# Group-norm statistics over half the columns on all 128 partitions, and a statistics pass whose matrix products are all 64 columns wide

## The chip, the cores and the metric

The kernel runs on the 8 cores of one Trainium2 chip. Each core works by itself; the time is the device time of the slowest core in microseconds (us). TensorE (PE in the profile) multiplies matrices out of SBUF into PSUM, VectorE (DVE), ScalarE (ACT) and GpSimd (POOL) compute on rows, SyncE (SP) issues the transfers.

## The reference

Four layers are applied to x of shape 32 x 192 x 64 x 64, each as `x = x + layer(gn(x))`, where `gn` is a group norm with 32 groups. The change touches the first layer only:

```
h = relu(gn(x))
y = depthwise 3x3 convolution of h, dilation 2, padding 2
z = pointwise 192x192 product of y
out = x + (z - mean(z)) * rsqrt(var(z) + 1e-5) * gamma + beta     # mean and var over all 32 images
```

The batch-norm mean and variance need z of all 32 images. Every core therefore makes y for the whole batch, but not z: the moments of z follow from the sum of y and from the 192 x 192 matrix of products y y^T (the Gram matrix).

## The kernel before

`convolution_layer` has two parts. The first is the statistics pass. It runs over 256 steps: 16 pairs of images, and for each pair 16 chunks of 12 channels (`STEPS`, `CHUNK`). A step works on a buffer `patches[:, s % 7]` that holds 2 images x 12 channels x 64 columns on 128 partitions, 768 KB, which SP fetches when the convolution seven steps earlier has ended (L207 to L211). One group of the group norm is 6 channels of an image, so that a step has four groups ("2 images x 2 jobs"). Two steps make a "double", which shares one round of the small scale arithmetic. The passage of a step over the engines:

- DVE, `see` (L405 to L418): four `bn_stats` over 64 partitions x 384 elements (the other 64 partitions repeat the same pixels shifted), then four `bn_aggr` into `mv`. This runs four steps ahead (`LEAD`).
- POOL (L242, L244): squares the mean and adds the variance; PE, `mix` (L332): one product with the 128 x 128 matrix `mean_mix` spreads the average over all partitions, once a double; DVE, `copy_mixed` (L424, L425) copies it out; POOL (L248 to L259): variance, clamp, power -0.5 (`rstd`) and `shift`, in five steps that follow one another.
- ACT (L273): four activations make relu(rstd * x + shift) in place, 128 x 384 each; they wait for `scaled`, the end of the POOL chain.
- PE, `convolution` (L302): 24 products of a 128 x 64 Toeplitz matrix with 128 x 64 columns. Image 0 goes to the PSUM partitions 0 to 63, image 1 to 64 to 127, in turns. In fp32 each product is two MATMUL records with a weight load (LDWEIGHTS) each, so 48 records.
- DVE (L446) and ACT (L279) each copy half of the result into `y`, 128 x 384.
- PE, `gram` (L319 to L324), from the 17th step on: the Gram products of the pair before, four slots a step. A slot has one product with 128 weight columns and 129 moving columns (L319, two records) and two corner products with 64 weight columns (L323, L324, two records each).

The order on every engine is written out by hand; PE runs `convolution(s)`, `gram(s)`, and after every odd step `mix`. After 256 steps PE has 16 `gram` steps with no convolution beside them; then comes a short tail for mean and variance. The second part (`turn`, `pointwise`) makes z for the core's own 4 images, and after it come three more layers that are unchanged.

Three PE phases are called C (convolution), G (L319) and K (the corner products L323, L324) below, and M is the `mix`.

Of the kernel before, what the change touches and what calls it, by code (L numbers as in the profile page):

```python
# [8 lines left out]
P = 128  # L9
# [87 lines left out]
def convolution_layer(nc, x, chunks, x_own, par, x_out, raw_out, pairs=ALL_PAIRS, own=PAIRS):  # L97
# [14 lines left out]
    SETS = IMAGES * JOBS  # L112
    PATCHES = TOKENS // 64
    BUFFERS = 7
    BANKS = 4
    LEAD = 4
# [3 lines left out]
    WIDTH = GROUP * PATCHES  # L120
    COLS = TILES * P

    with ExitStack() as ctx:
        sb, ps, sem = makers(nc, ctx, "stat_")
        patches = sb("patches", [P, BUFFERS, IMAGES, CHUNK, PATCHES])
# [3 lines left out]
        raw = sb("raw", [64, 2, SETS, 6])  # L129
        mv = sb("mv", [P, 2, 2 * SETS, 2])  # L130
        group = sb("group", [P, 2 * SETS, 2])
        minus_mean = sb("minus_mean", [P, 2 * SETS])
        var = sb("var", [P, 2 * SETS])
        sq = sb("sq", [P, 2 * SETS])
        rstd = sb("rstd", [P, 2, 2 * SETS])
        shift = sb("shift", [P, 2, 2 * SETS])
# [10 lines left out]
        raw_x = sb("raw_x", [P, own, TILES, 8, 6])  # L147

# [5 lines left out]
                 [spare[:, 0:TOKENS], y_before[:, 0:TOKENS], y_before[:, TOKENS:2 * TOKENS]]]  # L154
        at = TOKENS
# [3 lines left out]
        at += 384  # L159
        turned_ab, turned_bc = (spare[:, at + 1024 * n:at + 1024 * n + 1024].rearrange("p (k n) -> p k n", k=2) for n in range(2))  # L160
# [3 lines left out]
        CORNER = 256  # L164
        mix_ps = ps("mix_ps", [P, 512])
# [4 lines left out]
        seen, aggregated, squared, mixed, copied = (sem(n) for n in ("seen", "aggregated", "squared", "mixed", "copied"))  # L170
        scale_steps, scaled, normalised = sem("scale_steps"), sem("scaled"), sem("normalised")
# [17 lines left out]
        def evacuate(s, j):  # L189

            c = CHUNK * (s % CHUNKS) + GROUP * j
            return (y[:, s // CHUNKS % 2, :, c:c + GROUP].rearrange("p n c -> p c n"),
                    conv_ps[:, (JOBS * s + j) % BANKS, 0:WIDTH].rearrange("p (c n) -> p c n", n=PATCHES))

# [4 lines left out]

        @block.sync  # L200
        def _(sp):
            for s in range(BUFFERS):
                sp.dma_start(patches[:, s], chunks[s // CHUNKS, s % CHUNKS]).then_inc(patches_in[s], 16)
# [3 lines left out]
            for s in range(BUFFERS, STEPS):  # L207

                sp.wait_ge(conv_made, JOBS * (s - BUFFERS + 1))
                sp.dma_start(patches[:, s % BUFFERS], chunks[s // CHUNKS, s % CHUNKS])\  # L210
# [11 lines left out]
            for t in (1, 2):  # L222

                sp.wait_ge(turned, -(-t * TOKENS // (PER * (CH + 1))))
                load_own(1, t)
# [9 lines left out]
        def _(pool):  # L235
            pool.wait_ge(prepared, 1)
            for d in range(DOUBLES):
# [16 lines left out]
                if d >= 2:  # L254

                    pool.wait_ge(normalised, 2 * d - 2)
# [1819 lines left out]
```

## Time and profile before

| | us |
|---|---|
| median of 3 runs (2683.11 to 2689.76) | 2686.48 |
| the profiled execution | 2695.63 |
| its span, first to last instruction, slowest core (core 0) | 2693.8 |
| spans of the 8 cores | 2668.4 to 2693.8 |
| PE busy in the whole span | 1993.1 (74%) |
| DVE busy | 2107.2 (78%) |
| ACT busy | 1626.9 (60%) |
| POOL busy | 401.4 (15%) |
| data moved by the core's DMA engines | 379.84 MB |

All rows are of core 0. The statistics pass fills the first 936 us: up to 38 us nothing is convolved, from 38 to 91 us C runs alone, from 91 to 908 us C and G/K run in turns, from 908 to 936 us G/K run alone. A time "idle before" is that of an engine that had nothing to do; a record's duration is longer than the distance between two starts, since matmuls are pipelined, so phases are measured from start to start.

### The profile page before, as it was taken

Reading aid. Unit: us, or ns where it says so; the run is one execution under the profiler, and the core shown is the slowest. Engines: PE = TensorE matmul, PEld = TensorE weight load, DVE = VectorE, ACT = ScalarE, POOL = GpSimd, SP = SyncE. Lnnn points to the kernel's source line nnn. Section 1 sums busy time; section 2 is a strip of 40 time slices with the busy share of each in tenths; the row PEclk is TensorE's granted clock in tenths of the full one; section 3 lists DMA queues with packets and bytes.
Section 4 is the critical chain, followed back from the end, with each engine's and each line's share of the span. In section 5 each row is a group of like instructions: output and inputs, shape, how many; then the busy total and the mean of one; then the engine's idle time right before and its main releaser. Section 6 shows DMA issues by size and latency. Waiting matters only on the chain. (4 is left out here: it accounts for less than half of the span.)

```text
span 2693.8 us, 62835 instructions; the slowest of 8 cores (2668.4 to 2693.8 us)
## 1 busy us (share of the span) xinstructions
PE 1993.1 (74%) x26252; PEld 1429.2 (53%) x26252; DVE 2107.2 (78%) x4484; ACT 1626.9 (60%) x2493; POOL 401.4 (15%) x915
## 2 busy tenths in 40 slices
PE   3899999999999999558584646444676563875765
PEld 2899999999999855357272211121211121255553
DVE  5888989999999347564844999998999999665554
ACT  4988999999999422144340666555657565525432
POOL 2443444444444100010000000000000000000000
PEclk9889999999999989788686867776888786988777
DMA  8766666666666512530445000121121214760135
GB/s 271 235 218 224 235 235 237 237 238 237 235 237 235 183 63 94 163 101 1 152 165 177 0 22 13 59 77 52 35 71 66 75 50 147 250 190 1 59 129 164
DMA packets 117163, 379.84 MB, mean 141 GB/s; under 512 B 10256, under 2 KB 23184, under 8 KB 114064
## 3 DMA queue, kind: packets, MB, share of 16 engines
q1 hardware_dynamic: 109968, 363.24, 40.2%
q10 hardware_dynamic: 6912, 12.59, 1.2%
q8 instruction: 207, 3.39, 0.5%
q14 instruction: 76, 0.62, 0.1%
HBM read 312.44 MB, written 63.36 MB: 140 GB/s over the span
## 5 line engine op out<-in xcount | busy, mean ns | idle before, releaser
L273 ACT ACTIVATE stat_patches<-stat_patches,stat_shift,stat_rstd 128x384 f32<-128x384 f32 x1024 | 635.3, 692 | 88.0 <-POOL stat_shift L259 87.7
L412 DVE BATCH_NORM_STATS2 stat_raw<-stat_patches 64x6 f32<-64x384 f32 x1024 | 489.6, 535 | 24.5 <-DMA stat_patches<-patches 24.4
L302 PE MATMUL stat_conv_ps<-stat_patches,held 128*64 128x64 f32 x12288 | 420.8, 226 | 7.8 <-ACT stat_patches L273 4.0
L302 PEld LDWEIGHTS stat_conv_ps<-stat_patches,held 128*64 128x64 f32 x12288 | 391.0, 141 | 13.3 <-ACT stat_patches L273 5.0
L319 PE MATMUL stat_gram_ps<-stat_y 128*128 128x129 f32 x2048 | 301.5, 291 | 0.0
L319 PEld LDWEIGHTS stat_gram_ps<-stat_y 128*128 128x128 f32 x2048 | 252.0, 193 | 17.7
L1468 ACT ACTIVATE wkv_own<-wkv_gap,wkv_col 128x512 f32<-128x512 f32 x96 | 69.2, 721 | 264.5 <-DVE wkv_gap L1711 259.0
L279 ACT ACTIVATE stat_y<-stat_conv_ps 128x384 f32<-128x384 f32 x256 | 218.3, 853 | 12.4 <-PE stat_conv_ps L302 11.8
L446 DVE COPY stat_y<-stat_conv_ps 128x384 f32<-128x384 f32 x256 | 211.1, 825 | 7.4 <-PE stat_conv_ps L302 7.4
L257 POOL TENSOR_TENSOR stat_rstd<-stat_var,stat_half 128x8 f32<-128x8 f32 x128 | 213.2, 1665 | 10.7
L1733 DVE TENSOR_TENSOR_SCAN wkv_past<-wkv_own,wkv_past,wkv_gap 128x512 f32<-128x512 f32 x168 | 214.6, 1278 | 0.0
L324 PE MATMUL stat_gram_ps<-stat_y 128*64 128x65 f32 x2048 | 175.9, 230 | 0.0
L323 PE MATMUL stat_gram_ps<-stat_y 128*64 128x64 f32 x2048 | 175.8, 230 | 0.0
L1008 PE MATMUL f_vec_ps<-f_planes,f_conv 64*64 64x256 f32 x768 | 88.6, 577 | 95.7 <-DVE f_again L1197 60.9
L323 PEld LDWEIGHTS stat_gram_ps<-stat_y 128*64 128x64 f32 x2048 | 140.3, 139 | 31.6
L1590 PE MATMUL wkv_job_ps<-held,wkv_wk 128*128 128x512 f32 x96 | 64.2, 756 | 105.3 <-ACT wkv_kvg L1488 49.4
L324 PEld LDWEIGHTS stat_gram_ps<-stat_y 128*64 128x64 f32 x2048 | 140.2, 139 | 0.0
L1590 PE MATMUL wkv_job_ps<-held,wkv_wr 128*128 128x512 f32 x96 | 64.8, 763 | 98.0 <-ACT wkv_kvg L1488 76.9
L1705 DVE TENSOR_TENSOR_SCAN wkv_top<-wkv_col,wkv_top,wkv_kvg 128x512 f32<-128x512 f32 x96 | 123.3, 1285 | 5.4 <-ACT wkv_kvg L1460 5.1
L1739 DVE SCALAR_TENSOR_TENSOR wkv_ratio<-wkv_past,wkv_col,wkv_own 128x1024 f32<-128x1024 f32 x96 | 123.0, 1281 | 1.8
L74 POOL TENSOR_TENSOR f_gn_rstd<-f_gn_var,f_gn_half 128x3 f32<-128x3 f32 x4 | 3.4, 850 | 782.4 <-DVE f_gn_sq L87 782.4
L1590 PE MATMUL wkv_job_ps<-held,wkv_wv 128*128 128x512 f32 x96 | 66.1, 777 | 71.1 <-ACT wkv_kvg L1460 71.1
(269 smaller groups left out, 4063.8 us busy)
## 6 DMA issues: line engine op xcount, KB each, us to landing
stat_patches<-patches SPq DMA_DIRECT2D x256, 768.0 KB, 4.6
f_again<-after SPq DMA_DIRECT2D x24, 768.0 KB, 5.7
held<-after SPq DMA_DIRECT2D x20, 768.0 KB, 8.6
after<-wkv_h ACTq DMA_DIRECT2D x48, 256.0 KB, 2.0
wkv_h_again<-after SPq DMA_DIRECT2D x16, 768.0 KB, 5.9
after<-f_again SPq DMA_DIRECT2D x12, 768.0 KB, 5.6
out<-f_again SPq DMA_DIRECT2D x12, 768.0 KB, 6.5
held<-L_toeplitz SPq DMA_DIRECT2D x1, 6144.0 KB, 24.6
```

Of the source, the lines that this page charges most:

```text
L257: pool.tensor_tensor(rstd[:, d % 2, :], var[:, :], half[:, :], ALU.pow).then_inc(scale_steps, 1)
L273: ins = act.activation(at, at, ACT.Relu, bias=shift[:, n // 2 % 2, k:k + 1], scale=rstd[:, n // 2 % 2, k:k + 1])
L279: act.activation(to, of, ACT.Copy).then_inc(read_act, 1)
L302: ins = pe.matmul(conv_ps[64 * image:64 * image + 64, b % BANKS, PATCHES * c:PATCHES * (c + 1)], toeplitz[:, CHUNK * (s % CHUNKS) + GROUP ...
L319: ins = pe.matmul(bank[:, 0:2 * B3 + 1], here[:, n, 0:2 * B3], here[:, n, B3:CH + 1], start=(n == 0), stop=(n == PATCHES - 1), skip_group_ ...
L323: pe.matmul(bank[0:64, CORNER:CORNER + B3], a, a, start=False, stop=(n == PATCHES - 1), skip_group_check=True)
L324: ins = pe.matmul(bank[64:128, CORNER:CORNER + B3 + 1], c, here[:, n, 2 * B3:CH + 1], start=False, stop=(n == PATCHES - 1), skip_group_che ...
L412: ins = dve.bn_stats(raw[:, s % 2, image * JOBS + g, :], patches[0:64, s % BUFFERS, image, GROUP * g:GROUP * (g + 1), :].rearrange("p c n ...
L446: dve.tensor_copy(to, of).then_inc(read_dve, 1)
L1590: pe.matmul(bank, w[:, BLOCK[t, t], :], of(t), start=True, stop=False)
L1705: dve.tensor_tensor_scan(flip(d, top[:, d, BODY[d]]), col[:, MINUS_DECAY, t:t + 1].to_broadcast([P, T]), flip(d, k[:, c * T:(c + 1) * T]), ...
L1733: dve.tensor_tensor_scan(flip(d, past[:, d, which, :]), flip(d, own[:, u % 3, which, SHIFTED[d]]), flip(d, gap[:, u % 2, :]), past[:, d, w ...
```

## The change

- Every PE product of the statistics pass now has 64 weight columns. L319 becomes two products of 64 weight columns and 129 moving columns, one for each half of the PSUM partitions. `mix` becomes four products of 64 weight columns and 16 moving columns.
- Statistics: the patches get 4 more columns (68), and their order is such that the last 32 hold each pixel once over all 128 partitions. `bn_stats` runs over 128 partitions x 192 elements. `bn_aggr` is gone: POOL turns the two raw halves of `bn_stats` into moments (three small instructions instead of two), `mix` averages both, and DVE adds the two halves (`reduce_sum`, two instructions in the place of two).
- Centring instead of normalising: relu(x - mean) goes into the convolution, and 1/sigma is multiplied in when PSUM is copied out. So ACT and DVE wait only for `copied` before the convolution, and for `scaled` at the copy. Of the four groups ACT centres three, DVE the fourth (a new `tensor_scalar`, 128 x 384). `shift` is gone; `rstd` has 4 columns instead of 8, for three doubles in turn.
- The chunk of a step has 4 x 408 elements in a partition, fetched as four pieces of 1632 bytes (816 KB), instead of one of 6144 bytes.
- `y` holds its columns in the new order; the second part looks them up by `SLOT`. One of its loads goes to another place in SBUF, the piece that it had to wait for with `turned` is another.

```diff
-        patches = sb("patches", [P, BUFFERS, IMAGES, CHUNK, PATCHES])
+        patches = sb("patches", [P, BUFFERS, IMAGES, CHUNK, COLUMNS])
...
+        def chunk_of(s):
+            return (patches[:, s % BUFFERS].rearrange("p i (g c) n -> p (i g) (c n)", g=JOBS),
+                    chunks[s // CHUNKS, s % CHUNKS].rearrange("k p n -> p k n"))
...
         @block.gpsimd
-                pool.wait_ge(aggregated, 2 * d + 2)
-                pool.wait_ge(mixed, d)
-                pool.tensor_tensor(sq[0:64, :], mv[0:64, d % 2, :, 0], mv[0:64, d % 2, :, 0], ALU.mult).then_inc(scale_steps, 1)
-                pool.wait_ge(scale_steps, 5 * d + 1)
-                pool.tensor_tensor(mv[0:64, d % 2, :, 1], mv[0:64, d % 2, :, 1], sq[0:64, :], ALU.add).then_inc(squared, 1)
+                pool.wait_ge(seen, 2 * d + 2)
+                if d >= 2:
+                    pool.wait_ge(mixed, d - 1)
+                pool.tensor_tensor(squares[:, :, :], means, means, ALU.mult).then_inc(scale_steps, 1)
+                pool.tensor_scalar(terms, spreads, -1.0 / (GROUP * COUNTED // 2), None, ALU.mult).then_inc(scale_steps, 1)
+                pool.wait_ge(scale_steps, 5 * d + 2)
+                pool.tensor_tensor(terms, terms, squares[:, :, :], ALU.subtract).then_inc(squared, 1)
                 pool.wait_ge(copied, d + 1)
...
-                pool.tensor_tensor(rstd[:, d % 2, :], var[:, :], half[:, :], ALU.pow).then_inc(scale_steps, 1)
-                pool.wait_ge(scale_steps, 5 * d + 5)
-                pool.tensor_tensor(shift[:, d % 2, :], minus_mean[:, :], rstd[:, d % 2, :], ALU.mult).then_inc(scaled, 1)
+                if d >= SCALES:
+                    pool.wait_ge(read_dve, 2 * (d - SCALES + 1))
+                    pool.wait_ge(read_act, 2 * (d - SCALES + 1))
+                pool.tensor_tensor(rstd[:, d % SCALES, :], var[:, :], half[:, 0:2 * JOBS], ALU.pow).then_inc(scaled, 1)
...
         @block.scalar
-                    act.wait_ge(scaled, n // 2 + 1)
-                    for image in range(IMAGES):
-                        for g in range(JOBS):
-                            at = patches[:, n % BUFFERS, image, GROUP * g:GROUP * (g + 1), :].rearrange("p c n -> p (c n)")
-                            k = n % 2 * SETS + image * JOBS + g
-                            ins = act.activation(at, at, ACT.Relu, bias=shift[:, n // 2 % 2, k:k + 1], scale=rstd[:, n // 2 % 2, k:k + 1])
+                    act.wait_ge(copied, n // 2 + 1)
+                    for image, g in ACT_CENTRES:
+                        at, offset = centring(n, image, g)
+                        ins = act.activation(at, at, ACT.Relu, bias=offset)
...
-                    act.activation(to, of, ACT.Copy).then_inc(read_act, 1)
+                    act.wait_ge(scaled, s // 2 + 1)
+                    by, to, of = evacuate(s, 1)
+                    act.activation(to, of, ACT.Copy, scale=by).then_inc(read_act, 1)
...
         @block.tensor
+                    if j == 1:
+                        pe.wait_ge(last_normalised, s + 1)
...
-                    ins = pe.matmul(bank[:, 0:2 * B3 + 1], here[:, n, 0:2 * B3], here[:, n, B3:CH + 1],
-                                    start=(n == 0), stop=(n == PATCHES - 1), skip_group_check=True)
+                    for part in (slice(0, B3), slice(B3, 2 * B3)):
+                        pe.matmul(bank[part, 0:2 * B3 + 1], here[:, n, part], here[:, n, B3:CH + 1],
+                                  start=(n == 0), stop=(n == PATCHES - 1), skip_group_check=True)
...
-                pe.matmul(mix_ps[:, 0:4 * SETS], mean_mix[:, :], mv[:, d % 2, :, :].rearrange("p k c -> p (k c)"),
-                          start=True, stop=True).then_inc(mixed, 1)
+                for to, of in ((MEANS, means), (MOMENTS, second[:, d % 2, :])):
+                    for part in (slice(0, 64), slice(64, 128)):
+                        ins = pe.matmul(mix_ps[part, to], mean_mix[:, part], of, start=True, stop=True)
+                ins.then_inc(mixed, 1)
...
         @block.vector
-                        ins = dve.bn_stats(raw[:, s % 2, image * JOBS + g, :],
-                                           patches[0:64, s % BUFFERS, image, GROUP * g:GROUP * (g + 1), :].rearrange("p c n -> p (c n)"))
+                        ins = dve.bn_stats(raw[:, s // 2 % 2, s % 2 * SETS + image * JOBS + g, :], job(s, image, g)[:, :, COLUMNS - COUNTED:COLUMNS])
                 ins.then_inc(seen, 1)
-                dve.wait_ge(seen, s + 1)
-                for k in range(SETS):
-                    ins = dve.bn_aggr(mv[0:64, s // 2 % 2, s % 2 * SETS + k, :], raw[:, s % 2, k, :])
-                ins.then_inc(aggregated, 1)
...
             for s in range(-LEAD, STEPS):
+                if s + LEAD < STEPS:
+                    see(s + LEAD)
                 if s % 2 == 0 and 0 <= s + 2 < STEPS:
                     copy_mixed((s + 2) // 2)
-                if s + LEAD < STEPS:
-                    see(s + LEAD)
+                if 0 <= s + 1 < STEPS:
+                    at, offset = centring(s + 1, *DVE_CENTRE)
+                    dve.wait_ge(copied, (s + 1) // 2 + 1)
+                    dve.tensor_scalar(at, at, offset, 0.0, ALU.add, ALU.max).then_inc(last_normalised, 1)
                 if s >= 0:
                     dve.wait_ge(conv_made, JOBS * s + 1)
                     y_free(dve, s)
-                    to, of = evacuate(s, 0)
-                    dve.tensor_copy(to, of).then_inc(read_dve, 1)
+                    dve.wait_ge(scaled, s // 2 + 1)
+                    by, to, of = evacuate(s, 0)
+                    dve.tensor_scalar(to, of, by, None, ALU.mult).then_inc(read_dve, 1)
```

## Rows read from the trace of the kernel before

**Rows 1.** The page, its first line.

```profile
span 2693.8 us, 62835 instructions; the slowest of 8 cores (2668.4 to 2693.8 us)
```

**Rows 2.** Busy time by stretch: PE, PEld, DVE, ACT, POOL, granted clock, DMA share, GB/s.

```profile
0.00:38.00 38.00, 1.24 (x6) 1.10 (x8) 9.89 (x41) 4.01 (x6) 3.51 (x13) 1.00 0.92 301
38.00:91.00 53.00, 34.73 (x832) 32.48 (x832) 49.83 (x165) 51.27 (x83) 24.29 (x60) 0.88 0.75 241
91.00:300.00 209.00, 208.49 (x4276) 193.38 (x4274) 178.17 (x594) 185.35 (x294) 86.36 (x205) 0.92 0.66 224
300.00:880.00 580.00, 577.15 (x12583) 535.53 (x12581) 525.61 (x1744) 541.37 (x862) 251.29 (x602) 1.00 0.69 236
```

**Rows 3.** Waits from 300 to 880 us: total us, times, longest.

```profile
DVE stat_group L424 <- PE stat_mix_ps L332: 48.3, 86, 1.8
ACT stat_patches L273 <- POOL stat_shift L259: 36.9, 85, 0.8
```

**Rows 4.** Timeline of PE, two steps: start, us, instruction, count.

```profile
500.80 1.16 PE L319 MATMUL stat_gram_ps<-stat_y 128*128 128x129 f32 x8
...
501.24 0.72 PE L319 MATMUL stat_gram_ps<-stat_y 128*128 128x129 f32 x5
...
501.89 0.27 PE L323 MATMUL stat_gram_ps<-stat_y 128*64 128x64 f32 x1
...
502.06 0.22 PE L323 MATMUL stat_gram_ps<-stat_y 128*64 128x64 f32 x1
...
502.35 0.22 PE L323 MATMUL stat_gram_ps<-stat_y 128*64 128x64 f32 x1
...
502.41 1.57 PE L302 MATMUL stat_conv_ps<-stat_patches,held 128*64 128x64 f32 x48
...
503.91 1.16 PE L319 MATMUL stat_gram_ps<-stat_y 128*128 128x129 f32 x8
...
505.61 0.40 PE L332 MATMUL stat_mix_ps<-stat_mv,stat_mean_mix 128*128 128x16 f32 x2
...
505.94 1.62 PE L302 MATMUL stat_conv_ps<-stat_patches,held 128*64 128x64 f32 x48
```

**Rows 5.** Timeline of DVE and ACT over the same step.

```profile
502.46 1.90 DVE L412 BATCH_NORM_STATS2 stat_raw<-stat_patches 64x6 f32<-64x384 f32 x4
...
504.69 0.81 DVE L446 COPY stat_y<-stat_conv_ps 128x384 f32<-128x384 f32 x1
...
502.58 2.50 ACT L273 ACTIVATE stat_patches<-stat_patches,stat_shift,stat_rstd 128x384 f32<-128x384 f32 x4 [0.40 <-POOL stat_shift L259]
...
505.00 0.84 ACT L279 ACTIVATE stat_y<-stat_conv_ps 128x384 f32<-128x384 f32 x1
505.64 2.46 ACT L273 ACTIVATE stat_patches<-stat_patches,stat_shift,stat_rstd 128x384 f32<-128x384 f32 x4
```

**Rows 6.** The longest of POOL's instructions, whole span: busy us, mean ns, idle before.

```profile
L257 POOL TENSOR_TENSOR stat_rstd<-stat_var,stat_half 128x8 f32<-128x8 f32 x128 | 213.2, 1665 | 10.7
```

**Rows 7.** SP's DMA queue: packets, MB, share; 300 to 880, then 1900 to 2694 us.

```profile
q1 hardware_dynamic: 24762, 135.24, 67.7%
...
q1 hardware_dynamic: 40800, 76.60, 29.7%
```

**Rows 8.** Timeline of PE at the start; the wait before an instruction in brackets.

```profile
31.40 0.61 PE L332 MATMUL stat_mix_ps<-stat_mv,stat_mean_mix 128*128 128x16 f32 x2 [31.40 <-DMA stat_affine<-L_affine]
37.37 0.61 PE L332 MATMUL stat_mix_ps<-stat_mv,stat_mean_mix 128*128 128x16 f32 x2 [5.36 <-POOL stat_mv L244]
...
89.03 0.44 PE L332 MATMUL stat_mix_ps<-stat_mv,stat_mean_mix 128*128 128x16 f32 x2 [2.00 <-POOL stat_mv L244]
```

**Rows 9.** A stretch with a lower granted clock: busy times, then its PE timeline.

```profile
103.00:116.00 13.00, 13.00 (x260) 12.12 (x260) 10.64 (x35) 11.16 (x18) 5.57 (x13) 0.81 0.64 223
...
107.51 1.77 PE L302 MATMUL stat_conv_ps<-stat_patches,held 128*64 128x64 f32 x48
109.22 1.36 PE L319 MATMUL stat_gram_ps<-stat_y 128*128 128x129 f32 x8
```

More of the change, by code:

```diff
@@ L120, in convolution_layer @@
     WIDTH = GROUP * PATCHES
+    COUNTED = PATCHES // 2
+    COLUMNS = PATCHES + 4
+    SLOT = [column_order().index(17 * (n // 16) + n % 16) for n in range(PATCHES)]
+    SCALES = 3
     COLS = TILES * P
@@ L158, in convolution_layer @@
         gram_sb, corner_sb, ident = spare[:, at:at + 129], spare[:, at + 129:at + 194], spare[:, at + 256:at + 384]
[L159 to L160 removed]
+        turned_ab, turned_bc = (turned_rows[:, n] for n in range(2))
         conv_ps = ps("conv_ps", [P, BANKS, 512])
@@ L221, in _ @@
             load_own(1, 0)
-            for t in (1, 2):
-                sp.wait_ge(turned, -(-t * TOKENS // (PER * (CH + 1))))
-                load_own(1, t)
+            load_own(1, 2)
+            under = range(-(-TOKENS // (CH + 1)))
+            sp.wait_ge(turned, max(n // PER for n in range(PATCHES) if SLOT[n] in under) + 1)
+            load_own(1, 1)
             for q in range(own):
@@ L362, in turn @@
                 for i in range(PER):
-                    here = y[:, q, PER * part + i, :]
+                    here = y[:, q, SLOT[PER * part + i], :]
                     pe.transpose(turn_ps[:, P * i:P * (i + 1)], here[:, 0:P], ident)
@@ L396, in _ @@
         def _(dve):
-            dve.memset(half[:, :], -0.5)
+            dve.memset(half[:, :], -0.5).then_inc(prepared, 1)
             dve.memset(ones[:, :], 1.0)
@@ L2017, with column_order @@
 OUTSIDE = -1e18
+def column_order():
+    counted = [n for n in range(68) if n % 17 % 2 == 0 and n % 17]
+    inner = [n for n in counted if n % 17 < 16]
+    return [n for n in range(68) if n not in counted] + inner + [n for n in counted if n % 17 == 16]
 def patches_of(x):
@@ L2025, in patches_of @@
     v = np.pad(v, [(0, 0)] * 6 + [(1, 1), (0, 0)], constant_values=OUTSIDE)
-    v = np.stack([v[:, :, :, :, :, :, m:m + half:2] for m in MEMBERS])
-    v = v.transpose(1, 3, 0, 5, 2, 4, 6, 8, 7)
-    return np.ascontiguousarray(v).reshape(BATCH // 2, CH // chunk, P, 2, chunk, 64)
+    ends = v[:, :, :, :, :, :, [1, 2, 3, half]]
+    v = np.stack([np.concatenate([v[:, :, :, :, :, :, m:m + half:2], ends[:, :, :, :, :, :, n:n + 1]], axis=6) for n, m in enumerate(MEMBERS)])
+    v = v.transpose(1, 3, 0, 5, 2, 4, 6, 8, 7).reshape(BATCH // 2, CH // chunk, P, 2, chunk, 68)
+    v = v[..., column_order()]
+    v = v.reshape(BATCH // 2, CH // chunk, P, 4, chunk // 2 * 68).transpose(0, 1, 3, 2, 4)
+    return np.ascontiguousarray(v)
 def build(nc, x, patches, out, par):
```

71 lines of the change are left out of this document (42 added, 29 removed).

## The prediction

> **What bounds the kernel now.** I read the page first: its span [rows 1] gives no bound, since the kernel is a row of stages with different limits, and the change touches only the first. So the second view is busy time by stretch [rows 2]. From 300 to 880 us, the long even stretch of the statistics pass, PE is busy 577 of 580 us, ACT 541, DVE 526, POOL 251, and the DMA engines have a share of 0.69. PE leads, but ACT and DVE are only 6 to 9% behind: a shorter PE step is worth something only if both get shorter too. The third view, the waits of that stretch [rows 3], lists no wait of PE of any size; ACT waits 37 us for `shift`, DVE 48 us for the mix, and neither reaches PE. Then the timeline of PE [rows 4], from start to start, tells how a busy PE spends its time, and this is where the change aims:
>
> - G: 501.89 - 500.80 = 1.09 us for 8 records. In its middle the records follow each other by (0.72 - 0.27)/4 = 0.112 us (the five records from 501.24, less the last one's own 0.27), and 8 x 0.112 is 0.90. So some 0.19 us is lost at its two ends.
> - K: between 502.06 and 502.35 five pairs of records pass, 0.058 us a pair; 8 pairs would be 0.47. It takes 502.41 - 501.89 = 0.52 before a convolution, and 505.61 - 505.00 = 0.61 before a mix or a G.
> - C: 48 records in 1.57 - 0.22 = 1.35 us up to the start of the last, 0.0287 each, so 1.38 to 1.41 at that pace; it takes 503.91 - 502.41 = 1.50 after K and 1.55 after a mix.
> - M: 505.94 - 505.61 = 0.33 us for two records with hardly any columns.
>
> A double is 1.50 + 1.55 + 2 x 1.09 + 0.52 + 0.61 + 0.33 = 6.69 us; the stretch gives 580/86 = 6.74 (86 mixes [rows 3]). I use 6.74. Of it about 0.8 us lies where a 64-column product meets a 128-column one. The products themselves already run at one pace.
>
> **The parts of the change.**
>
> *PE in the even stretch.* C is unchanged: 1.41. G becomes 16 records. Two halves on different columns must run beside each other for this to work; C and K show that 64-column products do (two records in 0.058 us, while one 64-column record would by the pace of G need 0.112 x 64/129 = 0.056). I take 0.115 for a pair of 129 moving columns, 0.112 plus the few ns by which the second starts later, 8 x 0.115 = 0.92. K is 0.47. If no switch of width is left, the ends cost nothing. M is now 8 records of 16 columns. No row has this: the pace of C (0.029 a record, with a weight load of the same 64 columns) gives 0.23; twice that, if two short records in the same columns cannot hide their loads, 0.46; the far end is M's present cost per record, 0.33/2, times 8 = 1.3. I take 0.35, since C is the nearest row. Double: 2 x (1.41 + 0.92 + 0.47) + 0.35 = 5.95 us, or 2.98 a step. Saving 0.79 a double; there are 120 doubles with G beside C, so 95 us. Bounds of this part: 107 us with M at 0.25, and nothing below that line until M's far end, which would take 0.95 x 120 = 114 us and leave a loss of 19.
>
> *ACT.* Four activations start 0.605 us apart (505.00 - 502.58 = 2.42 for four), the copy adds 0.64 [rows 5]: 3.06 a step, which fits rows 2. With three activations 3 x 0.605 + 0.64 = 2.46, under 2.98. A scale read from SBUF was in every L273 already, so the copy's new scale is priced at nothing; cover 0.5 us a step.
>
> *DVE.* Four `bn_stats` over 384 elements take 1.90 us, 0.46 apart [rows 5]. With 192 elements: between 0.23 (halved) and 0.46 (no gain); near the first, so 4 x 0.26 = 1.05. The four `bn_aggr` go (some 0.3 us). The new centring of 384 elements is at most a `bn_stats` of the same size, 0.46. The copy is 0.81 or less. Two `reduce_sum` in the place of two small instructions: even. Sum 1.05 + 0.46 + 0.75 + 0.15 = 2.4 us a step, under 2.98. At the upper end of `bn_stats`, 3.2, DVE would be the bound; that needs the halving to bring nothing at all.
>
> *Waits that are added.* In the DVE queue `see` now stands before `copy_mixed`, so the centring, and behind it the copy, are queued behind a wait for the mix. The mix ends about 2.3 us after the middle of the convolution before, `see` ends about 1.8 after it, the two sums and the centring end at about 3.3: 0.2 us after the middle of the next C, where DVE's copy could start. The copy is needed two steps later, so it costs nothing; the cover is some 2 us. The convolution's second half waits for the centring, which was done a step earlier. The copies wait for `scaled`: POOL needs four instructions of 0.2 to 0.35 us and a power of at most 1.67 us [rows 6] after `copied`, 2.7 us, and has 6. POOL's first three instructions take about 0.9 us and the mix follows 3 us after `see`. All hidden, and ACT's 37 us of waiting [rows 3] goes.
>
> *Transfers.* A step fetches 816 KiB, 835,584 bytes, in 2.98 us: 280 GB/s. Now the queue moves 135.24 MB with 67.7% of 580 us, 344 GB/s when busy; with packets of a mean 1.9 KB later in the kernel 76.60 MB with 29.7% of 794 us, 325 GB/s [rows 7]. The pieces of 1632 bytes are nearest to the latter: 2.57 us a step, a share of 0.86. Hidden, with less cover than anything else here: the highest rate that rows 2 show for a whole stretch is 301 GB/s (2.78 us a step), with nothing convolved beside it.
>
> *Start.* The first mix waits for the loads until 31.40; the second follows 6 us later, after the chain mix, copy, POOL's power and shift, four activations [rows 8]. After the change POOL's 2.7 us are out of it and there are three activations: about 4 us less; the 4 extra columns cost 6% more data before it, under 1 us, taken as part of the rounding. Then 16 steps without G run at (89.03 - 37.37)/8 = 6.46 us a double, 3.23 a step, which is ACT's 3.06 and its waits. The new bound is the transfer, 2.57 to 2.78, before ACT's 2.46: I take 2.73, saving 0.5 x 16 = 8 us. Together 12.
>
> *End.* 16 steps of G and K alone: 1.09 + 0.61 = 1.70 now, 0.92 + 0.47 = 1.39 after; 5 us. The second part of the layer gets the same instructions in another order of columns; one load comes earlier, one at about the same turn, both far ahead of their use. Priced at nothing.
>
> **The sum.** 95 + 12 + 5 = 112 us. The profiled execution took 2695.6 (span 2693.8 and 1.8 around it), so 2583.6; the median of the runs is 9.1 us lower, so 2574.5. I give 2575.
>
> **The rivals.**
>
> *Transfers become the bound.* For it: all eight cores read at once, the pieces are odd in size, and while PE was the bound the queue never had to show more than 236 GB/s. Against: 301 GB/s in the first 38 us with all cores loading. If only 264 GB/s could be held, a little under the middle of 241 and 301, a step is 3.17 us: 0.19 x 240 = 46 us are lost, 2621.
>
> The Trainium skill (DMA: Bandwidth & Descriptors, "How a descriptor splits into AXI transactions") says that a descriptor that does not start on a 256-byte boundary also pays for the bytes below its start; a 1632-byte piece mostly does not. No row here shows it.
>
> *The clock.* Between 103 and 116 us core 0 was granted 0.81 of 2.4 GHz with PE busy all the time [rows 9]; from 300 to 880 it was 1.00 with PE just as busy [rows 2]. A PE with no gaps might be held at 0.81 throughout. There C's records are (1.77 - 0.27)/47 = 0.032 apart, 1.11 times as far as in rows 4, and the eight records of G take 1.36 instead of 1.16 us, 1.17 times. With 1.14 for all of it a double is 6.8 us, about what it is now, and only start and end are gained: 2695.6 - 9 - 17 = 2670.
>
> This is a rule of the Trainium skill (TensorE: Matmul & The Clock Gate, "The HAM clock gate"): once three cores of a die run dense matmuls, the die's clock goes to 13/16. By it the kernel before should have been at 0.81 from 91 to 908 us; the trace has that for a part of 91 to 300 and not after, so I give it little.
>
> *The switch stays.* If what costs 0.8 us a double is not the change of width but the change of phase (another bank, other operands), the ends remain and only start and end are gained: 2575 + 95 = 2670, and 2682 if M's extra records come on top with 0.1 us a double. Against: from K to C, both 64 wide, nothing is lost [rows 4].
>
> *The halves of G do not overlap* (the slower side). No row has two 64-column products with 129 moving columns side by side; they read the same SBUF columns and write one PSUM bank. If they run one after the other, G is 16 x 0.112 = 1.79 instead of 0.92: 0.87 x 256 = 223 us, 2798. It decides from 0.43 us a step (112/256), that is, with 8 pairs a step, from a pair at 0.17 us instead of 0.115.
>
> **How the numbers follow.** Forecast 0.66; transfers 0.13; clock 0.05; switch stays 0.05; halves in series 0.05; anything else that stops PE (DVE at its upper end, M at its far end) 0.06, half of it near no change. A measurement of this kernel tells about 0.3% (8 us) from no change. Faster by more: forecast, transfers, clock, most of "switch stays" and a part of the rest, 0.87; within 0.3% 0.06; slower 0.07. The forecast's own range is 2555 (M cheap, start 16 us, the 10 us that core 0 now loses to the lower clock gone) to 2600 (M 0.5, some stalls); it has to take in the transfers, so 2552 to 2635.
>
> **What would show it.** Right: in the even stretch C, G, K start 1.41, 0.92 and 0.47 us apart with no longer gap at the seams, 16 records of the new L319 pairwise 0.115 apart; a double at 5.95; ACT busy 0.8 and DVE 0.8 of it; DMA share about 0.86 at 280 GB/s; 16 last Gram steps at 1.39; first convolution near 34 us. Wrong: PE waiting for `stat_patches`, with DVE waiting for DMA (transfers); granted clock 0.81 (clock); gaps of 0.1 us at C to G and G to K (switch stays); G at 1.8 (series).

## The result and the profile after

The kernel became slower by 0.7%, not faster: 2712.6 us median (2698.2 to 2779.5, six runs) against 2684.8 us of the kernel before beside it, a ratio of 1.0073 with a 95% interval of 1.0048 to 1.0099. The cores of a die are in some runs granted a lower clock; the ratios leave such runs out and the medians given do not, and without two of them the median of the changed kernel is 2703.8 us. The forecast was 2575 us. The profiled execution took 2718.3 us, its span is 2716.5 us (core 2).

Busy time by stretch in the kernel after (columns as in [rows 2]):

```profile
0.00:38.00 38.00, 1.49 (x24) 1.38 (x26) 6.44 (x29) 4.42 (x7) 3.50 (x15) 1.00 0.94 299
38.00:88.00 50.00, 32.52 (x886) 30.80 (x884) 38.96 (x119) 36.92 (x65) 23.36 (x69) 0.95 0.93 279
300.00:880.00 580.00, 498.48 (x13819) 490.05 (x13821) 386.62 (x1170) 384.35 (x658) 226.92 (x657) 0.98 0.79 240
```

ScalarE and VectorE came down as worked out: from 541 and 526 us of 580 to 384 and 387. But PE came down as well, from 577 to 498 us: for 82 us of the stretch it does nothing. No engine is the bound any more, and the DMA engines move 240 GB/s at a share of 0.79, not 280. So the next view is what PE waits for. The waits from 300 to 800 us of the kernel after:

```profile
ACT stat_y L305 <- PE stat_conv_ps L330: 166.9, 143, 4.7
DVE stat_y L480 <- PE stat_conv_ps L330: 95.3, 142, 4.5
...
PE stat_conv_ps L330 <- issue: 60.8, 45, 2.9
...
PE stat_gram_ps L348 <- issue: 10.3, 6, 2.4
...
DVE stat_raw L443 <- DMA stat_patches<-patches: 4.5, 10, 0.9
```

Every other engine waits for PE, and PE waits for "issue", that is, for nothing that the profile names: no semaphore, no operand. VectorE waits only 4.5 us for patches, so late patches are not it. In the kernel before, the same view had 2.4 us of "issue" on PE in these 500 us. The timeline of PE shows one such wait from close by (the `...` stand for the records of the corner products between them):

```profile
327.57 1.62 PE L330 MATMUL stat_conv_ps<-stat_patches,held 128*64 128x64 f32 x48
328.99 1.08 PE L348 MATMUL stat_gram_ps<-stat_y 128*64 128x129 f32 x16
...
330.34 1.45 PE L330 MATMUL stat_conv_ps<-stat_patches,held 128*64 128x64 f32 x42
333.56 0.39 PE L330 MATMUL stat_conv_ps<-stat_patches,held 128*64 128x64 f32 x6 [1.77 <-issue]
333.73 0.49 PE L348 MATMUL stat_gram_ps<-stat_y 128*64 128x129 f32 x5
```

The undisturbed parts are what was forecast: C begins 1.42 us before G (328.99 - 327.57; 1.41 forecast). Then PE stops within a convolution whose operands are all there, and goes on 1.8 us later. Listed by record, these stops are periodic. From the records of the trace of core 2, each gap of over 0.3 us between 300 and 375 us:

```
resumes at us   gap us   MATMUL record no.   since the last gap
300.74          2.20     5758
311.86          0.92     6010                252
322.92          2.47     6262                252
333.56          1.99     6514                252
343.46          1.10     6766                252
352.98          0.93     7019                253
363.22          1.65     7271                252
373.55          1.75     7523                252
```

252 matmul records with their 252 weight loads and some waits are about 512 instructions. Counted in the records of the trace, waits included, these stops lie 511 to 513 instructions apart. That goes for the whole pass and all cores: of the 728 gaps of over 0.3 us, 726 fall on one and the same place of every 256 instructions (within three), and in the kernel before 62 of 65.

The profile also has a DMA queue, q8, that is marked "instruction" and moves packets of 16,384 bytes. In the whole changed kernel PE has 58,990 instruction records, 230.4 times 256, and q8 moves 230 such packets; in the kernel before PE has 53,104, 207.4 times 256, and q8 moves 207. So q8 brings PE's code, one packet for every 256 instructions.

PE enters a new block of 256 at 316.36 us, 126 matmul records before it resumes at 322.92. Around the gap that ends at 322.92 us the DMA view of the kernel after shows, from 316.4 to 320.6 us and from 320.6 to 321.7 us (the lines of its third part):

```profile
q1 hardware_dynamic: 618, 0.97, 90.5%
```

```profile
q1 hardware_dynamic: 223, 0.36, 91.2%
q8 instruction: 1, 0.02, 5.3%
```

No block of instructions in the first window, one in the second; it starts at 320.63, takes 0.94 us, and PE goes on 2.3 us after that start. In all ten gaps between 300 and 400 us the block starts 2.26 to 2.45 us before PE resumes. I read this as: PE is out of code. Over all cores the gaps of more than 0.3 us, from the first Gram product to the last convolution, sum to a median of 132.7 us; in the kernel before to 5.7.

A long stop also costs clock. On core 2, the slowest, the records of the granted clock fall to the lower level (1.2 GHz) in 12 stretches between 91 and 920 us, each of them beside a stop of 2.1 to 3.4 us; the other cores have 1 to 7. In such a stretch (from 601.5 us) C takes 605.36 - 603.08 = 2.28 us instead of 1.42.

### The profile page after: what moved, and what is told of

Its sections match the earlier page's. It is cut to its first block and busy times, and to the rows that moved or that the text cites. A ratio compares the mean times of both kernels' runs of the same rounds, so it can differ in the third digit from the quotient of the medians.

```text
span 2716.5 us, 68178 instructions; the slowest of 8 cores (2675.0 to 2716.5 us)
## 1 busy us (share of the span) xinstructions
PE 1887.3 (69%) x29068; PEld 1379.3 (51%) x29068; DVE 1931.7 (71%) x3715; ACT 1417.6 (52%) x2237; POOL 381.2 (14%) x1043
## 5 line engine op out<-in xcount | busy, mean ns | idle before, releaser
L330 PE MATMUL stat_conv_ps<-stat_patches,held 128*64 128x64 f32 x12288 | 444.1, 226 | 108.2 <-issue 104.5
L330 PEld LDWEIGHTS stat_conv_ps<-stat_patches,held 128*64 128x64 f32 x12288 | 410.1, 141 | 115.1 <-issue 110.5
L298 ACT ACTIVATE stat_patches<-stat_patches,stat_minus_mean 128x384 f32<-128x384 f32 x768 | 405.9, 596 | 32.5 <-DVE stat_minus_mean L455 32.5
L305 ACT ACTIVATE stat_y<-stat_conv_ps,stat_rstd 128x384 f32<-128x384 f32 x256 | 247.4, 966 | 304.1 <-PE stat_conv_ps L330 304.1
L480 DVE TENSOR_SCALAR stat_y<-stat_conv_ps,stat_rstd 128x384 f32<-128x384 f32 x256 | 234.9, 918 | 164.9 <-PE stat_conv_ps L330 164.7
L443 DVE BATCH_NORM_STATS2 stat_raw<-stat_patches 128x6 f32<-128x192 f32 x1024 | 285.9, 342 | 54.5 <-DMA stat_patches<-patches 53.7
L348 PE MATMUL stat_gram_ps<-stat_y 128*64 128x129 f32 x4096 | 294.7, 279 | 16.0 <-issue 16.0
L348 PEld LDWEIGHTS stat_gram_ps<-stat_y 128*64 128x64 f32 x4096 | 241.9, 140 | 21.8 <-issue 21.8
L352 PE MATMUL stat_gram_ps<-stat_y 128*64 128x64 f32 x2048 | 167.3, 226 | 0.1
L353 PEld LDWEIGHTS stat_gram_ps<-stat_y 128*64 128x64 f32 x2048 | 159.6, 142 | 5.8 <-issue 5.8
L352 PEld LDWEIGHTS stat_gram_ps<-stat_y 128*64 128x64 f32 x2048 | 159.4, 142 | 0.0
L286 POOL TENSOR_TENSOR stat_rstd<-stat_var,stat_half 128x4 f32<-128x4 f32 x128 | 132.9, 1038 | 10.7
```

What stands on the lines that cost most here:

```text
L286: pool.tensor_tensor(rstd[:, d % SCALES, :], var[:, :], half[:, 0:2 * JOBS], ALU.pow).then_inc(scaled, 1)
L298: ins = act.activation(at, at, ACT.Relu, bias=offset)
L305: act.activation(to, of, ACT.Copy, scale=by).then_inc(read_act, 1)
L330: ins = pe.matmul(conv_ps[64 * image:64 * image + 64, b % BANKS, PATCHES * c:PATCHES * (c + 1)], toeplitz[:, CHUNK * (s % CHUNKS) + GROUP ...
L348: pe.matmul(bank[part, 0:2 * B3 + 1], here[:, n, part], here[:, n, B3:CH + 1], start=(n == 0), stop=(n == PATCHES - 1), skip_group_check=True)
L352: pe.matmul(bank[0:64, CORNER:CORNER + B3], a, a, start=False, stop=(n == PATCHES - 1), skip_group_check=True)
```

## The experiments

The theory after this reading, A: PE's stream is fetched in blocks of 256 instructions; a block is asked for at about the time when PE enters the one before, and its transfer then waits on the DMA engines behind the patch transfers. The change makes PE use up a block faster and loads the DMA engines more. Rivals: B, the round trip is too long by itself for this pace of PE, whatever else is moved; C, the patches come late; D, the gaps come from another part of the change.

**A quarter of the transfers.**

```diff
-                sp.dma_start(*chunk_of(s))\
-                    .then_inc(patches_in[s % BUFFERS], 16)
+                to, of = chunk_of(s)
+                k = s // BUFFERS % 4
+                sp.dma_start(to[:, k:k + 1, :], of[:, k:k + 1, :])\
+                    .then_inc(patches_in[s % BUFFERS], 16)
```

> The changed kernel, but from the eighth chunk on only one of the four pieces of a chunk is fetched (a quarter of the bytes; the other three quarters of a buffer keep old values, so the statistics are of stale data). Theory A, PE's own instructions arrive late because their blocks of 16,384 bytes wait on the DMA engines behind the patch transfers: the gaps of 1 to 2.5 us every 252 matmul records vanish, a block's transfer begins less than 1 us after PE has begun the block before, PE's gaps above 0.3 us sum to under 20 us instead of 130, a double takes 5.8 us and the time is 2580 to 2600 us. Theory B, a block's round trip is too long for a PE that uses up 256 instructions in 4.5 us, whatever else is moved: the gaps stay and the time stays within 1% of 2712. Theory C, the patches themselves are late: faster as in A, but in the changed kernel's trace VectorE hardly waits for them, so I hold little of it.

Measured: 2546.3 us, a ratio of 0.942 (0.932 to 0.952) to the kernel before, and below the range that I had given. PE has no gap left (median of the cores 0.0 us), and a double takes (760.6 - 75.9)/120 = 5.71 us. Busy time from 300 to 700 us, PE at 400 of 400:

```profile
300.00:700.00 400.00, 400.00 (x11728) 400.00 (x11726) 326.87 (x998) 327.18 (x559) 193.72 (x557) 1.00 0.28 77
```

B has fallen: the number of PE instructions is the same and their blocks come in time. C would also speed up here, but all that VectorE waited for patches was 4.5 us of 500, against 71 us of "issue" on PE. The run is also better than A's 2580, because PE's own sum was set too high and the start is faster (below). The fall of the clock is out as well: PE is busy without a gap on all eight cores here, and all are granted 1.00 from 300 to 700 us.

**Half of the transfers.** The same with two of the four pieces (`k = s // BUFFERS % 2 * 2`, `k:k + 2`).

> The changed kernel with half of each chunk fetched from the eighth chunk on (two of four pieces, stale data in the rest). Theory A (a block of PE's instructions waits on the DMA engines behind the transfers): between the whole (block begins 3 us after its crossing, gaps of 133 us) and the quarter (0.5 to 0.9 us, no gap). A block may begin up to 1.7 us after the crossing without a gap (4.1 us of work in it less 2.4 for the block itself). I expect 1.2 to 1.8 us, gaps under 20 us and 2545 to 2570 us. If only a nearly idle set of engines helps, gaps over 50 us and over 2600.

Measured: 2559.1 us, a ratio of 0.952 (0.951 to 0.954); gaps of 8.7 us. The block's start moved as expected. The next table is made from the records of all cores between 320 and 720 us, for the runs of this section and the next ones. It takes each crossing of a block boundary at which PE did not stop, and gives the time from there to the start of the next block's packet (median); how many of these crossings had a stop at the boundary that followed, and its median length; and the sum of all gaps of a core.

```
                               crossing to   stop at the next    that stop,  all gaps,
                               packet, us    boundary            us          us
changed kernel                 3.15          250 of 258          1.47        133
one piece of 6528 bytes        2.99          251 of 260          1.33        118
two transfers at once          2.87          267 of 276          1.16        108
four transfers at once         2.64          221 of 264          1.13        112
four transfers, paced          2.51          195 of 239          1.09        102
two transfers, paced           2.37          221 of 290          0.99         96
half of the bytes              1.28           53 of 669          0.50          9
a quarter of the bytes         0.59            0 of 744          -             0
kernel before                  1.83           26 of 519          0.64          5.7
```

In the changed kernel PE has 4.09 us of work from a crossing to the stop and goes on 2.40 us after the packet's start (medians), so that the stop is 3.16 + 2.40 - 4.09 = 1.47 us. Where there is a stop, this sum holds by construction, since the 2.40 is measured at the stops. The crossings without a stop are what tests it: in every run of the table the packet had then begun at least 2.17 us before PE got to its block, and with half of the bytes 1.28 + 2.40 stays under 4.09.

Two things go with it that mostly every second boundary has a stop. PE's work between two boundaries is in turns 4.1 and 4.5 us, and after a stop the next packet starts 1.6 us after the crossing instead of 3.2. The second may come from the queues, which run down while PE stands still and no new transfer is issued; that was not taken apart.

**The kernel before with a quarter of the transfers** (a quarter of each chunk, `patches[:, s % BUFFERS, i, part]`, in turn).

> The kernel before, with the same cut as in the run with a quarter of the transfers (from the eighth chunk on one quarter of each chunk's bytes; stale data in the rest). Theory A (PE's blocks of instructions wait behind the transfers, and the kernel before was just slow enough to get them in time): PE's gaps above 0.3 us go from 6 to 0 us and nothing else changes: 2675 to 2690 us. If the transfers themselves had been a bound of the kernel before: 2640 us or less, and then what the quarter run gained would be no measure of the blocks' waiting.

Measured: 2681.0 us, a ratio of 0.998 (0.997 to 1.000): hardly a change. Gaps fell from 5.7 to 0.0 us. The kernel before really was bound by PE's own work; the same cut is worth 5.8% in the changed kernel (2546.3 against 2703.8 us) and 0.2% here.

**One part of the change alone: the narrow Gram product in the kernel before.**

```diff
-                    ins = pe.matmul(bank[:, 0:2 * B3 + 1], here[:, n, 0:2 * B3], here[:, n, B3:CH + 1],
-                                    start=(n == 0), stop=(n == PATCHES - 1), skip_group_check=True)
+                    for part in (slice(0, B3), slice(B3, 2 * B3)):
+                        pe.matmul(bank[part, 0:2 * B3 + 1], here[:, n, part], here[:, n, B3:CH + 1],
+                                  start=(n == 0), stop=(n == PATCHES - 1), skip_group_check=True)
```

> The kernel before with one part of the change alone: L319 as two products of 64 weight columns. 162 matmul records a double instead of 146. Without any trouble a double would be 6.1 to 6.2 us (PE 6.0, ScalarE 6.12). Theory A: 126 records now pass in 4.8 us, under the 5.3 to 5.7 us that a block took from its request, so gaps appear every 252 records and sum to 60 to 120 us: 2670 to 2715 us. If the gaps in the changed kernel came from its other parts (the pieces, the wait for the centring, the order on VectorE): no gaps here, and 2610 to 2625 us.

Measured: 2675.8 us, a ratio of 0.997 (0.995 to 0.998), and gaps of 90 us. D has fallen: with the old pieces, the old statistics and the old order on VectorE the "issue" waits are there. Waits of core 0 from 300 to 800 us:

```profile
ACT stat_patches L273 <- POOL stat_shift L259: 23.4, 57, 0.8
PE stat_conv_ps L302 <- issue: 22.7, 27, 1.8
...
PE stat_mix_ps L333 <- POOL stat_mv L244: 14.5, 39, 0.7
```

Not all of the 90 us is code, though: 53 us lie at the boundaries of 256 instructions, 36 us elsewhere, nearly all of it before a mix, where PE now waits for the statistics, the chain that the other half of the change shortens.

**The other way round: the changed kernel with the wide Gram product again.** (The diff above reversed, 8 records a step fewer.)

> The changed kernel with the Gram product again as one product of 128 weight columns (8 matmul records a step fewer). Theories A and B alike: 252 records last longer (152 instead of 168 a double, and the switches of width are back), so the gaps shrink to 20 to 50 us, while the switches cost 0.15 us at each end of G: a double of 6.4 to 6.5 us, the time 2650 to 2685 us, faster than both kernels. If the narrow products themselves were the loss, the same, but then the trace of the changed kernel would show G longer than 0.9 us, which it doesn't.

Measured: 2710.2 us, a ratio of 1.0065 (1.003 to 1.010), the same as with the narrow product. The gaps fell from 133 to 52 us, and the rest of a double rose to (911.2 - 86.2 - 52)/120 = 6.44 us, as expected. The time is 25 us above my range, and the run is not faster than the two kernels: against the kernel before 120 doubles gain 26 us (6.66 to 6.44 without gaps) and the start 5, but the gaps are 46 us more. The switch of width costs here what it cost before; G after C and C after K in this run:

```profile
340.81 1.16 PE L347 MATMUL stat_gram_ps<-stat_y 128*128 128x129 f32 x8
...
342.41 1.57 PE L330 MATMUL stat_conv_ps<-stat_patches,held 128*64 128x64 f32 x48
343.91 1.16 PE L347 MATMUL stat_gram_ps<-stat_y 128*128 128x129 f32 x8
```

343.91 - 342.41 = 1.50 for C and 342.41 - 340.81 = 1.60 for G and K, where the narrow form takes 1.42 and 328.99 to 330.34 = 1.35. So the narrow product does gain its 0.33 us a step, and in the changed kernel PE loses that gain again to code that comes late.

**More instructions and no more work, in the kernel before.**

```diff
                     for c in range(GROUP):
+                        for _ in range(3):
+                            pe.wait_ge(par_in, 16 * len(loads))
                         for image in range(IMAGES):
```

> The kernel before, with three waits on a semaphore that has long been reached put ahead of each pair of convolution products: 36 more wait instructions a step in PE's stream, no more work and the same transfers. Theory A: PE uses up a block of 256 instructions in 4.8 instead of 5.9 us, less than the 5.3 to 5.7 us that a block needs from its request, so gaps above 0.3 us appear at block boundaries and sum to 40 to 130 us; 2710 to 2810 us. If the number of instructions doesn't matter and only the narrow products do: no gaps and less than 30 us more (the waits' own time).

Measured: 2731.6 us, a ratio of 1.016 (1.014 to 1.018). Gaps rose from 5.7 to 29.9 us, below the 40 that I had set. The stream grew less than I thought: 150 blocks of 16,384 bytes in the pass instead of 138 (most of the added waits have no instruction of their own in the trace), so a block lasts 5.6 us instead of 5.8. Of all its gaps, 314 of 319 lie at a boundary of 256. The waits view from 300 to 880 us has this, against 2.8 us in the kernel before:

```profile
PE stat_conv_ps L304 <- issue: 18.6, 25, 1.7
```

The direction is A's, with no narrow product in it; of the 44 us that the run lost against the kernel before on its chip (2687.6), 24 are gaps; the rest is probably the waits' own time. It is the weakest of the tests.

**Bigger pieces, and less queued at a time.** First the changed kernel with the old layout of a chunk, one piece of 6528 bytes (the `...` stands for the same change where the chunks are laid out in memory):

```diff
-            return (patches[:, s % BUFFERS].rearrange("p i (g c) n -> p (i g) (c n)", g=JOBS),
-                    chunks[s // CHUNKS, s % CHUNKS].rearrange("k p n -> p k n"))
+            return patches[:, s % BUFFERS], chunks[s // CHUNKS, s % CHUNKS]
...
```

> The changed kernel with a chunk fetched as one piece of 6528 bytes in each partition, the layout of the kernel before. Theory A in the form that a block waits for the bytes queued ahead of it: no change beyond 0.5% (2700 to 2725 us). In the form that it waits for the number of descriptors ahead (32 of 1632 bytes on each engine instead of 8): the gaps fall to under 60 us and the time to 2640 us or less. Theory B: no change.

Measured: 2681.1 us, a ratio of 0.996 (0.992 to 1.000) to the kernel before, and some 23 us better than the changed kernel (2703.8). Neither form of my expectation: the gaps fell by 15 us only. The small pieces cost by themselves, some 0.9% of the kernel: of 22 us by which the Gram products end earlier, 15 are gaps, 2 the start and the rest spread. The DMA view from 88 us on (to 900 after, to 880 here) has q1 at 190.11 MB in 77.4% of 812 us, 302 GB/s when busy, and with whole pieces at 195.10 MB in 74.5% of 792 us, 331 GB/s:

```profile
q1 hardware_dynamic: 120125, 190.11, 77.4%
q8 instruction: 152, 2.49, 1.3%
```

```profile
q1 hardware_dynamic: 33628, 195.10, 74.5%
q8 instruction: 156, 2.56, 1.4%
```

The changed layout cut into four transfers (`for k in range(4): sp.dma_start(to[:, k:k + 1, :], of[:, k:k + 1, :])`):

> The changed kernel with each chunk issued as four transfers of one piece each, the same bytes and the same pieces. Theory A, if the engine turns from one queue to another between transfers: a block waits for a quarter of a chunk at most (0.7 us instead of up to 2.6), the gaps fall below 40 us and the time to 2600 to 2630 us. Theory A, if the engine turns between queues at another grain: no change, or slower by the four issues. Theory B: no change.

Measured: 2709.8 us, a ratio of 1.004 (0.998 to 1.009): unclear against both. Gaps 112 us, but VectorE now waits 49 us of 500 for patches. The packet of a block starts 2.64 us after the crossing instead of 3.15, and not within the 0.7 of the first form of my expectation: if the engines turn to the code's queue between transfers, it helps little.

The one-piece layout as two halves, the second issued when the Gram products of that step are done:

```diff
+                to, of = chunk_of(s)
+                for image in range(IMAGES):
+                    if image and s - BUFFERS >= CHUNKS:
+                        sp.wait_ge(gram_made, s - BUFFERS - CHUNKS + 1)
+                    sp.dma_start(to[:, image], of[:, image]).then_inc(patches_in[s % BUFFERS], 16)
...
```

> The changed kernel with the one-piece layout, each chunk fetched as two halves (3264 bytes a partition), the second only when the Gram products of that step are done, so that less is queued at a time. Theory A: the wait ahead of a block's transfer falls from 3 to 2 us, the gaps from 118 to 40 to 90 us and the time from 2681 to 2600 to 2655 us. If the wait depends on the load of the engines as such and not on how it is bunched: 2670 to 2690 us, no change.

Measured: 2665.4 us, a ratio of 0.9925 (0.990 to 0.996): faster than both kernels. Gaps 96 us instead of 118, and 10 us above my range in time, 6 in gaps. The two controls, both halves at once and the second half later:

> As the paced halves, but both halves go out at once, at the end of the convolution. Tells what of the step from one piece (2681 us, gaps of 118) to paced halves (2665, gaps of 96) is pacing and what is the cut in two transfers. If pacing: 2675 to 2690 us here. If the cut: 2660 to 2670.

> As the paced halves, but the second half goes out in the middle of the next convolution, about 2.2 us after the first instead of 1.4. If an even spread is what helps: gaps below those of the paced halves (96 us) and 2645 to 2665 us. If it is the mean load: within 0.3% of 2665. VectorE's wait for patches grows from 25 us (of 500) and could cost up to 20 us.

Measured: 2672.0 us (0.994, 0.993 to 0.996; gaps 108) and 2665.4 us (0.992, 0.990 to 0.993; gaps 98). Of the 16 us from 2681 to 2665 the cut brings about 9 (between runs on two chips, so roughly) and the pacing 7, and where in the step the second half goes makes no difference. The quarters spread over the step, in the changed layout:

> The changed kernel with its own layout, each chunk as four transfers spread over the step: two at the end of the convolution seven steps before, one after its Gram products, one in the middle of the next convolution. Theory A with bunching: gaps from 112 (four transfers at once) to 30 to 80 us, 2610 to 2660 us. Without: 2690 to 2710 us. VectorE may wait for the late quarter, which would show as a wait on the DMA of patches.

Measured: 2684.5 us (0.9995, 0.998 to 1.001), gaps 102 us, 70 us of 500 of VectorE waiting for patches. Better than four at once, no better than the kernel before, and between the two ranges that I had given. Cutting and pacing move the start of a block's packet by 0.8 us at most (3.15 to 2.37); fewer bytes moved it by 1.9 and 2.6.

## Why the prediction was wrong

*PE's own sum: right, a little too high.* Where no stop falls into it, G takes 0.885 us a step (0.92 forecast), K 0.463 (0.47), M 0.206 a double (0.35, so the pace of C was the right row), C 1.43 (1.41). The halves of G run side by side and the seams are gone. Without gaps, with a quarter of the bytes, a double is 5.71 us (5.95).

*ScalarE and VectorE: right.* Both are at 0.66 of the stretch and never the bound. `bn_stats` over half the elements takes 0.34 us, and the scaled copy from PSUM 0.92 and 0.97 instead of 0.83 and 0.85, within the cover.

*The added waits: right.* None of them shows as a wait of PE in the even stretch.

*Transfers: the step that failed.* I priced them only as what the patches need, found a share of 0.86 of the engines' time against 1, and called them hidden. For the patches that holds: VectorE waits 4.5 us of 500. But the DMA engines also bring PE's instructions, a term that my sum put at nothing, and those have a deadline. In the changed kernel PE reaches a block at which it stops with 4.1 us of work behind it since it entered the one before. The packet starts 3.2 us after the entry and is of use 2.4 us later, 5.6 us in all: hence the 1.5 us of a stop.

In the kernel before a block lasted (895.8 - 90.8)/138 = 5.8 us, and its packet started 1.8 us after the entry (median): 4.2 us in all, with 1.6 to spare. Only the longest waits, 3.7 us in the median of the few stops, went over it. So both sides moved. A double of the changed kernel is 15% shorter without gaps (5.71 for 6.74 us) and has 15% more matmul records (168 for 146); and with more bytes asked for in less time, at a DMA share of 0.79 for 0.69, a packet starts later.

The rows that I read carried no sign but a few "issue" waits, though the view behind [rows 7] lists the queue under the line that I took from it, 99 blocks in 580 us:

```profile
q8 instruction: 99, 1.62, 1.2%
```

Its share is small; what counts is its deadline. The change meets this limit before it meets any other, and my closing list of what would show it wrong did not have it. None of the rivals was the cause: the rival of the transfers was a rate of 264 GB/s with VectorE waiting, and the rate is 240 because PE stops; the clock was granted at 0.98 of full in the stretch, and what is missing follows the stops; the switch of width and the overlap were as forecast.

The Trainium skill (Runtime: NRT & Kernel Launch, "Instruction fetch mechanics") states that an engine's instructions are refilled in 16 KiB blocks of 256 while the current ones run, and that the cost of crossing a block is "mostly hidden". The blocks agree with the packets here (230 for 230.4 times 256 instructions); hidden it was in the kernel before (5.7 us) and is not in the changed one (133 us), and there the measurement decides. The same section gives PE room for 2048 instructions; here the packet of the next 256 starts in no run sooner than 1 us before PE enters the 256 ahead of them, and the stops recur mostly every 512.

*The start: 12 us forecast, 3 found.* The first Gram product begins at a median of 88.0 us (90.8 before). Two terms failed. The first convolution did not move, 38.2 against 37.9: in PE's order the mix of the second double stands before the first convolution, and it still waits, now for POOL's first chain to end, as the timeline of PE in the kernel after shows:

```profile
32.01 0.40 PE L364 MATMUL stat_mix_ps<-stat_raw,stat_mean_mix 128*64 128x16 f32 x4 [32.01 <-DMA stat_affine<-L_affine]
...
37.12 0.40 PE L364 MATMUL stat_mix_ps<-stat_raw,stat_mean_mix 128*64 128x16 f32 x4 [4.50 <-POOL stat_second L269]
...
37.57 4.89 PE L330 MATMUL stat_conv_ps<-stat_patches,held 128*64 128x64 f32 x96
```

And the 16 steps without G take 3.1 us each, not 2.73: there the transfers are the bound, as forecast, but at a share of 0.93 and 279 GB/s (835,584 bytes in 3.0 us). With a quarter of the bytes these steps take (75.9 - 38.0)/16 = 2.37 us, ScalarE's pace. So 1632-byte pieces reach less than the 325 GB/s that I took from 1.9 KB packets; busy, they reached 302.

*The end: right.* From the last convolution to the last Gram product 24 to 26 us on most cores, 28.3 before (5 us forecast, about 3 found).

*The sum.* Without the gaps, that is with a quarter of the transfers, the Gram products end at 785.7 us instead of 924.2, 138 us earlier and more than the 112 forecast. (12 of the 138 are a start that fewer bytes make faster.) In the changed kernel they end at 939.4 on the median core and at 964 on the slowest. Of the 154 us between 785.7 and 939.4, 133 are gaps, 12 the start (88.0 for 75.9) and 9 the doubles between the gaps (5.78 for 5.71 us), a part of it at the lower clock after a stop. What is left after the first layer differs by 5 to 10 us between profiles of one and the same code, and I read nothing into that.

What stays open: that a block's transfer waits behind patches in the same engine's queue is inferred from its start moving with the bytes, 3.2, 1.3 and 0.6 us. Another kind of contention between patches and code would look the same; the trace doesn't tell when a block is asked for, nor on which DMA engine it runs. Why small pieces cost more than their share in gaps (22 us of the pass, of which 15 are gaps) was not taken apart.

## What to carry to other kernels

Where one engine issues hundreds of short instructions in every few microseconds, its code is a stream with a deadline, and its supply suffers from the transfers of the data. Before making such an engine faster, or its products smaller and more numerous, take the time that 256 instructions last at the new pace and compare it with what a block needs from the entry into the one before: here 4.2 us in the kernel before and 5.6 in the changed one, as the DMA load rose with the pace. "Issue" waits at one place of every 256 instructions are the sign. Where it bound here, fewer bytes removed it (in runs that leave data out); fewer instructions cut the gaps from 133 to 52 us but cost as much in the switches of width; a better order of the same transfers gave 0.6%.

## What was not expected of the hardware

- PE mostly stops every 252 or 253 matmul records, for a median of 1.5 us, with all operands ready, when a step asks for 816 KB every 3 us; with 408 KB it hardly stops (8.7 us in all), with 204 KB not at all on most cores (three stops on eight cores, under 0.6 us each).
- A 16,384-byte block of instructions takes about 1.0 us as a packet, but PE goes on 2.4 us (median) after its start, and in no run less than 2.1.
- After stops of 2.1 to 3.4 us TensorE's granted clock fell to the lower level for a while, on one core 12 times, on the others 1 to 7 times.
- Two 64-column products with 129 moving columns run fully side by side: 16 records in 0.885 us, 0.111 a pair, against 0.112 for one 128-column record.
- Short products (16 moving columns) in turns on the two halves of the array cost 0.026 us a record, weight load included.
